# Convolution of four of eight tiles by ScalarE and GpSimd, front statistics off VectorE, long calls in parts, another order

### What is the reference?

```python
def block(x, t):                                    # x: 128 x 64 x 256, t: 128 x 512
    xr, gate = split(x @ W_in.T, 2)                 # 512 + 512 columns
    xr = xr + t[:, None, :]
    xc = silu(causal_depthwise_conv(xr, W_conv, taps=4) + b_conv)
    xn = (xc - mean(xc)) / sqrt(var(xc) + 1e-5) * ln_g + ln_b
    Bm, Cm, dt = split(xn @ W_xproj.T, 3)           # 16 states each
    dt = tanh(dt @ W_dt.T + b_dt) * 0.01
    Ad = 1 + dt * -tanh(A_log)
    Bd = Bm * min(norm(xn), 1)
    for s in range(64):                             # h: 16 states x 512, clipped each step
        h = clip(h * Ad[s] + Bd[s] * xn[s], -10, 10)
        y[s] = Cm[s] @ h
    x = x + ((y + D * xn) * silu(gate)) @ W_out.T
    # second layer: x scaled by t, normalised, 16 heads of attention over the 64 tokens,
    # weights modulated and demodulated by t; out = attn @ w.T + v @ u.T
    return x + modulated_attention(x, t)
```

### Which lines change?

Tiles 2, 4, 5 and 6 are convolved off TensorE: ScalarE scales the four shifted views of `xr` (sixteen calls), GpSimd adds them (three calls), and ScalarE takes the silu in place. The mean of the front statistics becomes a further column of the product with `gWxT`, the mean square a ScalarE call with an accumulated sum, and the four small steps behind them go to GpSimd. `project_in`, `convolve`, `project_gate`, `project_out` and `project_qk` are called in two halves, `sum_squares` and `squares_of_weights` in five parts, `demodulate` in eight and `split_b` in five; `project_wu` is now `project_u`, which needs only the values, and `project_w`. The scores get a negative scale, so the maximum is a minimum and the exponential has scale -1. Some calls of `gain`, `shift`, `first_rest`, `third_part`, `skip`, `style`, `block_keys`, `join` and `final` change between GpSimd and VectorE. The order of every list but SyncE's is another, and so is the table of banks. The tables named `..._BY_TWO` and `EXP_BY_HEAD` are empty, so what depends on them is not called. The fillers of `keep_busy` are 35 where they were 51.

```diff
+CONV_ELSEWHERE = (2,4,5,6)
-        gWxT = sb("gWxT", [P, MC, NPROJ])
+        gWxT = sb("gWxT", [P, MC, NPROJ + 1])
+        taps = sb("taps", [P, TAPS - 1, MC, P])
...
         @block.tensor
-            def convolve(n):
+            def convolve(n, h):
...
-                for m in range(MC):
+                for m in (2 * h, 2 * h + 1):
...
             def project_bc(n):
...
-                    mm = pe.matmul(ps[:, 0:NPROJ], xc[:, m, :], gWxT[:, m, :], start=(m == 0),
+                    mm = pe.matmul(ps[:, 0:NPROJ + 1], xc[:, m, :], gWxT[:, m, :], start=(m == 0),
...
+            def project_u(i):
+                pe.wait_ge(s["vs"], TPC * (i // 4 + 1))
+                ps = claim("fin", i)
...
+            def project_w(i):
                 pe.wait_ge(s["oT"], i + 1)
...
-            turn_bc(6); transpose_y(4); spread(5, 2); convolve(7); spread(5, 3); transpose_z(3); project_out(4)
...
+            project_qk(3, 0); transpose_y(4); project_qk(3, 1); spread(5, 1); project_out(4, 0)
+            project_out(4, 1); spread(5, 2); convolve(7, 0); spread(5, 3); turn_bc(6); scores(0); spread(5, 4)
...
         @block.scalar
+            def take_taps(n):
...
+                for k in range(TAPS):
+                    t0 = n % TPC * T + k
...
+                    for m in range(MC):
+                        at = xr[:, m, t0:t0 + T, :].rearrange("p t s -> p (t s)")
+                        if k == TAPS - 1:
+                            ins = act.activation(xc[:, m, :], at, ACT.Identity, bias=col["conv_b"][:, m:m + 1],
+                                                 scale=conv_w[:, m, k:k + 1])
+                        else:
+                            ins = act.activation(taps[:, k, m, :], at, ACT.Copy, scale=conv_w[:, m, k:k + 1])
+                ins.then_inc(s["tap"], 1)
...
             def silu(n):
...
+                if n in CONV_ELSEWHERE:
+                    flat = xc[:, :, :].rearrange("p m t -> p (m t)")
+                    ins = act.activation(flat, flat, ACT.Silu)
...
+            def take_mean(n):
...
+                act.activation(mean[:, :], product("proj", n)[:, NPROJ:NPROJ + 1], ACT.Copy, scale=-1.0)\
+                    .then_inc(s["mean"], 1)
+            def mean_square(n):
...
+                act.activation(z[:, :], product("xcT", n)[:, :], ACT.Square, scale=DI ** -0.5, accum_out=square[:, :])\
+                    .then_inc(s["sq_a"], 1)
...
         @block.gpsimd
+            def add_taps(n):
+                k = CONV_ELSEWHERE.index(n)
+                pool.wait_ge(s["tap"], k + 1)
+                tap = [taps[:, a].rearrange("p m t -> p (m t)") for a in range(TAPS - 1)]
+                tap.append(xc[:, :, :].rearrange("p m t -> p (m t)"))
+                for a in range(0, TAPS, 2):
+                    pool.tensor_tensor(tap[a], tap[a], tap[a + 1], ALU.add).then_inc(s["cva"], 1)
+                pool.wait_ge(s["cva"], 2 * k + 2)
+                pool.tensor_tensor(tap[3], tap[0], tap[2], ALU.add).then_inc(s["cv2"], 1)
...
-            def root_front(n):
+            def stats_front(n):
...
+                pool.tensor_scalar(mean2[:, :], mean[:, :], mean[:, :], -1e-5, ALU.mult, ALU.add).then_inc(s["m2_a"], 1)
...
+                pool.tensor_tensor(veA[:, :], square[:, :], mean2[:, :], ALU.subtract).then_inc(s["ve_a"], 1)
...
                 pool.tensor_tensor(rsA[:, n % 2:n % 2 + 1], veA[:, :], half_pow[:, 0:1], ALU.pow).then_inc(s["rs_a"], 1)
...
+                pool.tensor_tensor(nbA[:, n % 2:n % 2 + 1], mean[:, :], rsA[:, n % 2:n % 2 + 1], ALU.mult)\
+                    .then_inc(s["nb_a"], 1)
...
         @block.vector
-            def stats_front(n):
-                dve.wait_ge(s["xcT"], n + 1)
-                mean_var(n, "a", product("xcT", n), DI, bnA[:, :], mvA[:, :], veA[:, :], 1e-5)
...
-            def bias_front(n):
```

More of the change, by code:

```diff
@@ L33 @@
 NPROJ = 3 * DS
+EXP_BY_HEAD = ()
+CONV_ELSEWHERE = (2,4,5,6)
+STYLE_BY_TWO = ()
+SKIP_BY_TWO = ()
+GATE_BY_TWO = ()
+VALUES_BY_TWO = ()
 CLIP = 10.0
@@ L123, in build @@
         xc = sb("xc", [P, MC, P])
-        bnA = sb("bnA", [P, 6])
-        mvA = sb("mvA", [P, 2])
+        taps = sb("taps", [P, TAPS - 1, MC, P])
+        mean = sb("mean", [P, 1])
+        square = sb("square", [P, 1])
+        mean2 = sb("mean2", [P, 1])
         veA = sb("veA", [P, 1])
@@ L218, in build, with freed @@
                  "fold": (("w_folde", 0, 1),), "dsum": (("w_dsume", 0, 1),), "dt": (("w_dte", 0, 1),)}
+        def freed(kind, n):
+            if kind in ("sc0", "sc1"):
+                j = int(kind[-1])
+                return ((f"e{j}", n + 1) if (n, j) in EXP_BY_HEAD else (f"sub{j}", subtracted(n, j) + 1),)
+            for k, tiles, name in (("in", STYLE_BY_TWO, "xi"), ("ydT", GATE_BY_TWO, "yt"), ("v", VALUES_BY_TWO, "vi")):
+                if kind == k and n in tiles:
+                    return ((name, tiles.index(n) + 1),)
+            return tuple((name, per * n + first) for name, per, first in FREED[kind])
         def product(kind, n):
@@ L238, in of_pair, with subtracted, convolved @@
             return x_all[:, :, r, :].rearrange("p c (t b) -> p c b t", b=SPC)[:, :, b:b + 2, :]
+        def subtracted(i, j):
+            return sum((k, j) not in EXP_BY_HEAD for k in range(i))
+        def convolved(e, n):
+            elsewhere = sum(k <= n for k in CONV_ELSEWHERE)
+            if elsewhere:
+                e.wait_ge(s["tap"], elsewhere)
+            if n + 1 - elsewhere:
+                e.wait_ge(s["conv"], n + 1 - elsewhere)
         def chain_rows(j, k=ROWS):
@@ L392, in claim @@
                 if holder[b]:
-                    for name, per, first in FREED[holder[b][0]]:
-                        pe.wait_ge(s[name], per * holder[b][1] + first)
+                    for name, count in freed(*holder[b]):
+                        pe.wait_ge(s[name], count)
                 holder[b] = (kind, n)
@@ L420, in fold_norm, with sum_squares, project_in @@
                 mm.then_inc(s["w_fold"], 1)
[L422 to L436, removed]
-                for m in range(MC):
+            def sum_squares(w):
+                if w == 0:
+                    pe.wait_ge(s["w_sq"], 1)
+                    claim("dsum", 0)
+                pe.wait_ge(s["w_sq"], 2 + w)
+                ps = product("dsum", 0)
+                for c in range(KC):
+                    for k in range(KC):
+                        mm = pe.matmul(ps[:, (w * KC + c) * SEQ:(w * KC + c + 1) * SEQ],
+                                       sq_l1[:, w, k, c * P:(c + 1) * P], sq_cond[:, (0 if w < 3 else KC) + k, :],
+                                       start=(k == 0), stop=(k == KC - 1))
+                if w == 4:
+                    mm.then_inc(s["w_dsum"], 1)
+            def project_in(n, h):
+                if h == 0:
+                    pe.wait_ge(s[f"ld_x{min(n, 2) if n < TPC else 3}"], 16 * KC)
+                    pe.wait_ge(s["ld_win"], 16)
+                    claim("in", n)
+                ps = product("in", n)
+                for m in (2 * h, 2 * h + 1):
                     for k in range(KC):
@@ L440, in project_in @@
                                        start=(k == 0), stop=(k == KC - 1))
-                mm.then_inc(s["in_proj"], 1)
-            def convolve(n):
-                pe.wait_ge(s["dg"], MC)
-                pe.wait_ge(s["xr"], n + 1)
-                ps = claim("cv", n)
+                if h == 1:
+                    mm.then_inc(s["in_proj"], 1)
+            def convolve(n, h):
+                if h == 0:
+                    pe.wait_ge(s["dg"], MC)
+                    pe.wait_ge(s["xr"], n + 1)
+                    claim("cv", n)
+                ps = product("cv", n)
                 t0 = n % TPC * T
-                for m in range(MC):
+                for m in (2 * h, 2 * h + 1):
                     for k in range(TAPS):
@@ L453, in convolve @@
                                        stop=(k == TAPS - 1))
-                mm.then_inc(s["conv"], 1)
+                if h == 1:
+                    mm.then_inc(s["conv"], 1)
             def transpose_xc(n):
+                if n == 0:
+                    pe.wait_ge(s["ld_cols"], 16)
                 pe.wait_ge(s["xc"], n + 1)
@@ L513, in read_out, with project_gate @@
                 mm.then_inc(s["read"], 1)
[L515 to L519, removed]
+            def project_gate(n, h):
+                if h == 0:
+                    pe.wait_ge(s[f"ld_x{min(n, 2) if n < TPC else 3}"], 16 * KC)
+                    pe.wait_ge(s["ld_gate"], 16)
+                    claim("gate", n)
+                ps = product("gate", n)
+                for m in (2 * h, 2 * h + 1):
                     for k in range(KC):
@@ L530, in transpose_y, with project_out @@
                 mm.then_inc(s["ydT"], 1)
[L532 to L541, removed]
+            def project_out(n, h):
+                if h == 0:
+                    pe.wait_ge(s["ld_out"], 16)
+                    pe.wait_ge(s["ygT"], n + 1)
```

(159 more changed lines are left out.)

437 lines of the change are left out of this document (243 added, 194 removed), and 26 rows, old and new, of the table BANKS.

### What did one profiled run look like?

One profiled execution on the slowest core, in us unless ns is written; L12 is line 12 of the kernel. 1 busy time (PEld: TensorE's weight loads), 2 busy tenths in 40 slices (PEclk: granted clock), 3 DMA queues, 4 the chain that ended last, 5 costly groups with the idle time before them and its releaser, 6 DMA issues. The chain is left out here.

```text
span 277.8 us, 6465 instructions; the slowest of 8 cores (271.1 to 277.8 us)
## 1 busy us (share of the span) xinstructions
PE 257.1 (93%) x2275; PEld 193.0 (69%) x2275; DVE 200.8 (72%) x373; ACT 111.6 (40%) x263; POOL 106.7 (38%) x159
## 2 busy tenths in 40 slices
PE   0899996899999999999999999999999899959992
PEld 0899982774883885786687587387558649836892
DVE  5214354699899896796889878799888983494743
ACT  1745564233324234144223334363861124254820
POOL 4002338436644655717442644777000122050021
PEclk9999669999999999999999999999999999995999
DMA  5695270351612601601610270017000010000011
GB/s 109 164 291 151 59 110 20 87 73 38 112 23 58 107 9 47 117 12 28 116 32 2 65 107 1 21 39 115 3 0 2 1 41 21 0 19 2 2 30 47
DMA packets 18575, 15.85 MB, mean 57 GB/s; under 512 B 5984, under 2 KB 17376, under 8 KB 18416
## 3 DMA queue, kind: packets, MB, share of 16 engines
q1 hardware_dynamic: 18544, 15.44, 26.6%
HBM read 11.24 MB, written 4.19 MB: 56 GB/s over the span
## 5 line engine op out<-in xcount | busy, mean ns | idle before, releaser
L1149 DVE CUSTOM_DVE_ANT_0 g<-ps_u,g,hi 128x512 f32<-128x512 f32 x126 | 101.7, 807 | 21.7 <-PE ps_u L500 15.8
L511 PE MATMUL ps_y<-g,cms 128*32 128x512 f32 x256 | 31.2, 599 | 0.0
L451 PE MATMUL ps<-xr,diag 128*128 128x128 f32 x256 | 30.7, 278 | 0.0
L451 PEld LDWEIGHTS ps<-xr,diag 128*128 128x128 f32 x256 | 29.2, 192 | 1.2 <-issue 1.1
L500 PE MATMUL ps_u<-xs,Wb 64*128 64x512 bf16 x128 | 25.7, 386 | 0.9 <-DVE g L1149 0.7
L439 PE MATMUL ps<-x_all,WinT 128*128 128x128 f32 x112 | 16.1, 306 | 7.8 <-DMA WinT<-WinT_dram 7.8
L439 PEld LDWEIGHTS ps<-x_all,WinT 128*128 128x128 f32 x112 | 15.1, 218 | 8.6 <-issue 8.6
L913 POOL TENSOR_TENSOR rsA<-veA,half_pow 128x1 f32<-128x1 f32 x8 | 4.4, 549 | 42.0 <-DVE veA L1077 42.0
L521 PEld LDWEIGHTS ps<-x_all,WinT 128*128 128x128 f32 x128 | 16.3, 207 | 2.2 <-issue 2.2
L521 PE MATMUL ps<-x_all,WinT 128*128 128x128 f32 x128 | 17.8, 297 | 0.0
L500 PEld LDWEIGHTS ps_u<-xs,Wb 64*128 64x128 bf16 x128 | 6.5, 92 | 15.0 <-issue 9.3
(11 more groups left out here) (193 smaller groups left out, 505.0 us busy)
## 6 DMA issues: line engine op xcount, KB each, us to landing
xn_parts<-parts SPq DMA_DIRECT2D x24, 128.0 KB, 2.3
xs<-xn_parts SPq DMA_DIRECT2D x16, 192.0 KB
xs<-xn_parts SPq DMA_DIRECT2D x16, 128.0 KB
L1T<-L1T_dram SPq DMA_DIRECT2D x1, 1280.0 KB, 12.8
WinT<-WinT_dram SPq DMA_DIRECT2D x2, 512.0 KB, 9.8
xs<-xn_parts SPq DMA_DIRECT2D x16, 64.0 KB
out_dram<-room SPq DMA_DIRECT2D x8, 128.0 KB, 2.2
WoutT<-WoutT_dram SPq DMA_DIRECT2D x1, 512.0 KB, 14.7
```

The lines of the kernel that those rows point to most:

```text
L451: mm = pe.matmul(ps[:, m * P:(m + 1) * P], diag[:, m, k, :], xr[:, m, t0 + k:t0 + k + T, :].rearrange("p t s -> p (t s)"), start=(k == 0), ...
L511: mm = pe.matmul(ps_y[32 * w:32 * w + 32, :], cms[:, n % 2, w, 32 * u:32 * u + 32], g[:, 4 * w + u, :], start=(u == 0), stop=(u == 3))
L1149: dve._custom_dve(bass.dve_ops.TENSOR_ADD_SAT, out=g[:, t % RING, :], in0=ps_u[step % UB][:, :], in1=before, s0=hi[:, at], s1=lo[:, at]).t ...
```

### How long did it take before?

| | before |
|---|---|
| median of 3 runs | 281.39 us (280.8 to 282.74) |
| the profiled execution, its own time | 280.06 us |
| its span in the trace, slowest core | 277.8 us (cores 271.1 to 277.8) |
| TensorE busy | 257.1 us, 93% |
| VectorE busy | 200.8 us, 72% |
| ScalarE busy | 111.6 us, 40% |
| GpSimd busy | 106.7 us, 38% |
| mean granted clock of TensorE, by core | 0.969 to 0.984 |

### Did it help?

Faster: a run takes 8.6% less time than it did.

The changed kernel took 260.08 us (median of four runs, 256.72 to 289.55), the kernel before 281.69 us. The ratio is 0.914, with a 95% interval of 0.907 to 0.921: 24 us, or 8.6%, faster, which puts the changed kernel at 257.5 us. The ratio goes by the two undisturbed runs of the four (256.72 and 258.31 us), so it is lower than that of the medians.

The account below looks back on a forecast made before the run. TensorE was taken to bound the kernel from about 20 us to the scan's end. Convolutions 15.4, fillers 1 and tail 1.06, together about 17.5 us off 281.4, plus 3 for waits: 266.9, predicted 267 us, range 258 to 277.

Parts of the forecast that it names:

- TensorE bounds the scan steps: From about 20 us to the scan's end TensorE sets the time; busy 19.92 us of the stretch from 100 to 120.
- four convolutions less are worth 15.4 us: Eight convolutions keep TensorE busy for 30.7 us, 3.84 us a tile; four leave it, taking 15.4 us off.
- 3 us given back in waits behind the longer chain: Chain to xc grows from some 5 us to 10 us; waits there and on GpSimd and VectorE return 3 us.
- VectorE has little slack, and the statistics only cost ScalarE and GpSimd time: VectorE keeps 128 scan steps, 103 us; with the statistics' square ScalarE stays near 140 us and GpSimd near 120 us.
- Fillers: 1 us: Fillers fall from 51 to 35, 4.4 us at 0.28 us each; most stand in the start, so 1 us counted.
- The tail: 1.06 us: In the last pair the u product no longer waits for oT, which takes 1.06 us off the tail.
- The way to the slow side: TensorE waits inside tiles, clock falls, 3.3 us lost in each of five tiles: 285 us; slower by over 1%: 0.08.

### Why was the prediction right in direction and too small?

The main cause of the 24 us is less work on TensorE among the scan steps, where TensorE set the pace, and it paid only together with the rest of the change. Before, TensorE was busy for 175.8 of the 177.9 us from the first to the last scan step, VectorE for 152.2. The change took 18.1 us off the first and 8.7 off the second, and the stretch became 16.1 us shorter. With TensorE's time of the four convolutions put back as products on zeros the kernel took 272.05 us, 14.3 us more; with only the front statistics put back on VectorE it took 269.28 us, 13 us more. The two losses add up to more than the 24 us, so they cannot be added: each is what its part is worth beside the other. The convolutions do not bring their gain without the rest: the same four moved in the old order, alone, made the kernel before 16 us slower (298.22 us). The statistics alone in the old order were not tried.

The prediction had 14.5 us for the whole. It had the direction and the largest term right. The steps that failed are the sizes of two smaller terms of its sum, the fillers (1 us, where about 4.6 came off) and the tail behind the last scan step (1.06 us, where 4.9 came off). What left VectorE had no term at all.

Point by point:

- **TensorE bounds the scan steps, and four convolutions less are worth 15.4 us.** Right in the new kernel: products on zeros that kept TensorE busy for 13.2 us more cost 14.3 us, with an uncertainty of about 3. Their size was right too: on core 0 the convolutions among the scan steps took 23.0 us of TensorE before and 8.1 after. As a rule it is wrong: in the old order, with the same tiles cut to one tap and nothing added elsewhere, 8.6 us less of TensorE's busy time brought 4.8 us.
- **3 us given back in waits behind the longer chain.** For the new order the size was near: TensorE's idle time among the scan steps rose by 2.0 us. But the step treated the move and the order as one and priced only their waits. In the old order the chain gave back all that the move gained and 16 us more, so the new order and what goes with it is what keeps the waits small, and the prediction gave no reason for that. The near hit is in part luck.
- **VectorE has little slack, and the statistics only cost ScalarE and GpSimd time.** There was no term for what leaves VectorE. By the trace 8.7 us left it among the scan steps, and putting the statistics back cost 13 us, 8.9 among the scan steps and 3.7 ahead of them on the mean of the cores. With them back VectorE was busy for 88% of the scan steps; whether the loss is its time or the place of these calls in its list was not taken apart.
- **Fillers: 1 us, since waits take their place and most of them stand in the start.** This step failed. Among the scan steps the lists have 40 fillers before and 19 after; ahead of them there are three more than before, and in the tail two. So 21 left the stretch where TensorE was full. At 0.22 us each the 21 are 4.6 us of TensorE's time, and in the changed kernel such time lengthens the scan steps: 64 fillers more cost 14.3 us, 0.22 us each. For the old order the reason given is right: 21 fillers fewer among its scan steps made the kernel before 3.3 us slower, at a clock of 0.79 in tile 0's stretch.
- **The tail: 1.06 us.** This step failed too. The part behind the last scan step became 4.9 us shorter. The u product's place was worth 1.7 us by the trace of the kernel with it undone. The rest is 1.3 us less of busy time, most of it because a stretch of 3.4 to 6.8 us at the lower clock in the middle of the tail of four of the eight cores is gone, and shorter waits, which no run isolated.
- **The way to the slow side, TensorE waiting inside each tile and its clock falling.** It did not come in the changed kernel: seven cores have no fall of the clock among the scan steps, the slowest has two of 3.4 us. It is what the kernel with the convolutions moved does in the old order, at a mean clock of 0.90 there. But the clock is not the whole of it: with the convolutions moved in the old order and fillers on TensorE in their place the clock rose to 0.96 and the time stayed, at 298.19 us. Of the 15.4 us that the scan steps of that kernel are longer than before, 9.6 are idle time of TensorE.

The longest waits of TensorE in the tail of core 0, before the change:

```profile
PE ps L602 <- ACT room L850: 1.6, 2, 1.2
PE ps_y L586 <- DVE room L305: 1.1, 1, 1.1
PE ps L632 <- ACT room L863: 0.5, 1, 0.5
```

and after it, where these two are all:

```profile
PE ps L657 <- ACT room L1009: 0.5, 1, 0.5
PE ps_u L641 <- DVE room L1428: 0.3, 1, 0.3
```

The columns are the total, the number of waits and the longest. Before, TensorE stood for the exponentials (1.6 us), for the blocked keys (1.1 us) and for the copy of the turned attention output (0.5 us); after, calls that need none of them stand in between.

The new order alone, without the moved convolutions and the statistics, was not tried, so how much of the 24 us it brings by itself stays open. It, or what else changed with it, is worth something: with TensorE's time put back the changed kernel was still 3.5% faster than the kernel before, and with the statistics put back 4.0%. The effect of the calls in halves stays open too. The 1.3 us ahead of the first scan step were not isolated; there every core had 6.8 to 10.2 us at the lower clock before, and after two have 3.4 us and the others none.

The Trainium skill, "Perfetto Trace Analysis", section "Optimizing Scalar/DVE Operations", says that where VectorE is saturated, handing work to ScalarE may make sense. This case agrees as far as it goes: VectorE was busy for 86% of the scan steps and not all of them, a part of the statistics went to GpSimd, and the move was worth 13 us, with ScalarE busy for 87.3 of 160.2 us among the scan steps of core 0.

### What carries over to other kernels?

Credit what leaves the second busiest engine of a stage too, and do not take the busiest engine's time as the whole price; here TensorE was busy for 99% of the scan steps and VectorE for 86%, and time put back on either cost 13 to 14 us. Work moved to a longer chain on other engines has to be priced in the order it will run in: find, in each fixed list, which unrelated call stands right behind the new one and who waits for it; here a 0.55 us root behind three sums and one more call stopped the scan for 3.25 us. Count where the fillers stand, too, and not only how many there are. Fillers belong to an order: the same 21 fewer made the old order slower, and the new one does without them, so try taking them out again after each new order.

### What did the runs show of the hardware?

- Waits that are short beside the stage went ahead of a fall of the clock. In the old order with the moved convolutions, the granted clock of core 0 went from 1.00 to 0.50 at 94.6 us, after 4.6 us in which TensorE was busy for 3.32 us, and in a wait of 1.3 us for the scan on VectorE, its longest in the 30 us before. In the window from 95 to 110 us TensorE was then busy for 13.31 us, at a granted clock of 0.56. The Trainium skill, "TensorE: Matmul & The Clock Gate", section "HAM oscillation — how this bites in real kernels", tells of falls behind waits on transfers; here the trace shows one behind waits on another engine's calls.
- A lower clock hides removed work: TensorE's busy time among the scan steps was 175.8 us before and 175.5 us with 21 products fewer.
- The same elementwise call of 128x512 fp32 (`dx<-xn,rows`, in the kernel before) took 1.27 us on GpSimd and 0.69 us on VectorE, a factor of 1.83. The Trainium skill, "GPSIMD Engine Reference", section "3.1 Elementwise — side-by-side cycle accounting", has 1.96 for a sum of longer rows; the traces agree roughly.
- A filler of 512 bf16 columns took 0.21 to 0.22 us in the chain of waits at the full clock, though its group in the page has a mean of 379 ns for one: a sum over many in a row goes by the shorter time.
